# Head experts: the down products of both halves issued in one run at one unit

**Profile.** One profiled execution on the slowest core, in us unless ns is written; L12 is line 12 of the kernel. 1 busy time (PEld: TensorE's weight loads), 2 busy tenths in 40 slices (PEclk: granted clock), 3 DMA queues, 4 the chain that ended last, 5 costly groups with the idle time before them and its releaser, 6 DMA issues.

```text
span 1745.6 us, 44990 instructions
## 1 busy us (share of the span) xinstructions
PE 1508.3 (86%) x18392; PEld 923.6 (53%) x18392; DVE 1098.5 (63%) x2790; ACT 1255.9 (72%) x1537; POOL 353.3 (20%) x280
## 2 busy tenths in 40 slices
PE   3537987787789999999999999999988999999996
PEld 2436876676654545555454555445444555545553
DVE  6987245655554565667656465755578777778763
ACT  0453233443379999999999999999985677677664
POOL 7451754011050020201102020000001111221121
PEclk9767999998999999999999999999999999999998
DMA  8402112152233344434423343343200000000000
GB/s 306 149 1 68 52 55 65 49 127 58 56 86 74 72 105 92 93 84 91 95 65 80 91 105 90 74 90 68 83 4 1 7 1 7 7 7 7 7 1 13
DMA packets 71950, 112.75 MB, mean 65 GB/s; under 512 B 14656, under 2 KB 56896, under 8 KB 71360
## 3 DMA queue, kind: packets, MB, share of 16 engines
q1 hardware_dynamic: 65600, 95.09, 22.2%
q0 software_dynamic: 6144, 14.76, 2.7%
HBM read 41.36 MB, written 18.35 MB: 34 GB/s over the span
## 4 chain that ended last, share of the span: by engine, by line
PE 40%; ACT 23%; issue 14%; DVE 11%; POOL 1%; DVEq 1%; ACTq 0%; POOLq 0%
ACT C_probs L2195 20%; PE C_ps_s L1406 7%; PE C_ps_s L1415 7%; PE C_ps_s L858 6%; DVE C_den_t L2367 3%; PE C_ps_o L2090 3%; PE C_ps_o L1431 2%; PE C_ps_s L824 2%; PE C_ps_p L1396 2%; PE C_ps_s L2075 2%; ACT B_hidden L927 2%; PE C_ps_s L845 2%; POOL C_o_t L2240 1%; PE C_ps_s L813 1%; PE C_ps_p L2032 1%
## 5 line engine op out<-in xcount | busy, mean ns | idle before, releaser
L2195 ACT ACTIVATE C_probs<-C_ps_s 128x1024 f32<-128x1024 f32 x832 | 772.2, 1065 | 28.8 <-PE C_ps_s L2075 25.8
L2090 PE MATMUL C_ps_o<-C_probs,C_values 128*16 128x256 f32 x6656 | 440.0, 382 | 7.5 <-DVE C_o_t L2363 6.9
L1494 ACT ACTIVATE D_hidden<-C_ps_s,D_b_up 128x1024 f32<-128x1024 f32 x256 | 275.4, 1114 | 135.6 <-PE C_ps_s L1406 135.4
L2075 PE MATMUL C_ps_s<-C_queries,C_keys 32*128 32x256 f32 x3328 | 211.4, 328 | 26.8 <-ACT C_probs L2195 25.6
L2090 PEld LDWEIGHTS C_ps_o<-C_probs,C_values 128*16 128x16 f32 x6656 | 154.5, 95 | 145.8 <-ACT C_probs L2195 9.9
L2075 PEld LDWEIGHTS C_ps_s<-C_queries,C_keys 32*128 32x128 f32 x3328 | 126.8, 183 | 155.4 <-ACT C_probs L2195 117.7
L1406 PE MATMUL C_ps_s<-D_up_in,D_w_up_r 128*128 128x512 f32 x512 | 186.5, 446 | 2.0 <-ACT D_hidden L1494 2.0
L2240 POOL TENSOR_TENSOR C_o_t<-C_o_t,C_den_t 128x512 f32<-128x512 f32 x32 | 40.9, 1277 | 696.9 <-DVE C_den_t L2367 696.9
L858 PE MATMUL C_ps_s<-B_w_dn,B_hidden 128*128 128x128 f32 x736 | 100.5, 294 | 55.2 <-DVE B_unit_lo L1079 35.8
L1509 POOL TENSOR_TENSOR D_gated<-D_gated,D_gated 128x1024 f32<-128x1024 f32 x32 | 76.3, 2383 | 323.5 <-DVE D_gated L1634 323.5
L1415 PE MATMUL C_ps_s<-D_hidden,D_w_down 128*32 128x512 f32 x1024 | 137.7, 610 | 0.8 <-ACT D_hidden L1494 0.8
(11 more groups left out here) (309 smaller groups left out, 2302.2 us busy)
## 6 DMA issues: line engine op xcount, KB each, us to landing
C_keys<-C_k_hi SPq DMA_DIRECT2D x128, 200.1 KB, 4.1
C_ctx_t<-ctx_t_dram SPq DMA_DIRECT2D x16, 800.5 KB, 4.4
C_keys<-C_k_lo SPq DMA_DIRECT2D x64, 200.1 KB, 4.1
B_sorted_rows<-B_zeros SPq DMA_DIRECT2D x2, 2944.0 KB, 14.7
B_unit_in<-B_sorted_rows SPq DMA_DIRECT2D x46, 128.0 KB, 2.4
B_result_rows<-B_unit_out SPq DMA_DIRECT2D x46, 128.0 KB, 1.8
C_queries<-C_q_hi SPq DMA_DIRECT2D x128, 32.0 KB, 1.9
B_w_up<-L_ffn_w_up_dram SPq DMA_DIRECT2D x1, 2304.0 KB
```

Source lines behind the costliest of these rows:

```text
L1494: nc.scalar.activation(hidden[:, u % RING, :, :], ps_u[u % 2][:], ACT.Gelu, bias=b_up[:, u % PAIRS:u % PAIRS + 1]).then_inc(s_hid, 1)
L2075: m = T.matmul(ps_s[bank(k, 2 * step + j // 2)][:, j % 2, i, :], keys[rows, parity, g, kt * P:(kt + 1) * P], queries[rows, parity, g, :], ...
L2090: m = T.matmul(ps_o[32 * j:32 * j + 2 * DK, g % 2, :], values[:, parity, kt, g * HG + j, :], probs[:, slot(parity, 2 * step + j // 2), j % ...
L2195: nc.scalar.activation(probs[:, slot(parity, n)], ps_s[bank(k, n)][:], ACT.Exp, scale=SCORE_SCALE1).then_inc(s_exp, 1)
```

**Old kernel.**

- median of 3 executions: 1750.25 us
- profiled execution, its own time: 1747.45 us
- its span: 1745.6 us
- TensorE products, busy: 1508.3 us (86%)
- ScalarE, busy: 1255.9 us (72%)
- VectorE, busy: 1098.5 us (63%)
- GpSimd, busy: 353.3 us (20%)
- line 1406, up products: 512 products, 186.5 us
- line 1415, down products: 1024 records, 137.7 us

**Reference program.**

```python
h = x @ Wm + bm
t = h.reshape(bs * L_ * H, HD)            # HD = 16
logits = t @ expert_emb
w = softmax(logits)
topw, topi = top_k(w, 2)                  # of 16 experts
hmid = gelu(einsum('td,edi->tei', t, W1) + b1)     # 64 hidden numbers an expert
eo = einsum('tei,eio->teo', hmid, W2) + b2         # the down products
comb = (take_along_axis(eo, topi) * topw).sum(axis=1)
out = comb.reshape(bs, L_, d) @ Wo + bo
```

**Modification.** At unit 4v+5 TensorE issued the four down products of `s` = 0 and at unit 4v+6, behind that unit's up product and preparation product, the four of `s` = 1. Now all eight are issued at unit 4v+5. The waits ahead of them and the signal behind the last one are the same; VectorE's timetable is not changed.

```diff
-    DOWN_AT = timetable((4 * v + 5 + s, (v, s)) for v in range(QUADS) for s in range(2))
+    DOWN_AT = timetable((4 * v + 5, v) for v in range(QUADS))
...
-        def down(k, v, s):
-            if s == 0:
-                pe.wait_ge(s_hid, UNITS * k + 4 * v + 4)
-                wait(pe, s_read, QUADS * k + v)
-            for i in range(4):
-                m = T.matmul(ps_e[32 * i:32 * i + 32, s, :], w_down[:, v % EG * 4 + i, :],
-                             hidden[:, (4 * v + i) % RING, s, :], start=True, stop=True)
-            if s == 1:
-                m.then_inc(s_down, 1)
+        def down(k, v):
+            pe.wait_ge(s_hid, UNITS * k + 4 * v + 4)
+            wait(pe, s_read, QUADS * k + v)
+            for s in range(2):
+                for i in range(4):
+                    m = T.matmul(ps_e[32 * i:32 * i + 32, s, :], w_down[:, v % EG * 4 + i, :],
+                                 hidden[:, (4 * v + i) % RING, s, :], start=True, stop=True)
+            m.then_inc(s_down, 1)
...
-                for table, visit in ((DOWN_AT, down), (OUT_AT, out)):
-                    if u in table:
-                        what, of_before = table[u]
-                        if not of_before:
-                            visit(k, *what)
-                        elif not first:
-                            visit(k - 1, *what)
+                if u in DOWN_AT:
+                    v, of_before = DOWN_AT[u]
+                    if not of_before:
+                        down(k, v)
+                    elif not first:
+                        down(k - 1, v)
...
-            for s in range(2):
-                down(BLOCKS - 1, QUADS - 1, s)
+            down(BLOCKS - 1, QUADS - 1)
```

More of the change, by code:

```diff
@@ L1450, in experts @@
                         job(k + 1, 1 - parity, jobs_before(k) + n, kind, arg)
-                for table, visit in ((DOWN_AT, down), (OUT_AT, out)):
-                    if u in table:
-                        what, of_before = table[u]
-                        if not of_before:
-                            visit(k, *what)
-                        elif not first:
-                            visit(k - 1, *what)
+                if u in DOWN_AT:
[4 more added lines that the diff above has]
+                        down(k - 1, v)
+                if u in OUT_AT:
+                    what, of_before = OUT_AT[u]
+                    if not of_before:
+                        out(k, *what)
+                    elif not first:
+                        out(k - 1, *what)
                 if first:
```

**Outcome.** The changed kernel takes 1764.89 us (1761.51 to 1767.96) against 1750.25 us, each the median of five executions. The medians differ by 14.6 us, to the slower side; 15 us faster was forecast. The profiled execution took 1767.96 us, its span is 1766.2 us.

A forecast was written before the change was run, and what follows sets the result against it. TensorE was taken to bound the head experts; 0.3 us saved in each of 64 quadruples gave 19 us, less 4 us given back: 1750 - 15 = 1735 us, range 1723 to 1747, faster by over 0.5% with chance 0.73.

The forecast's parts named there:

- There TensorE sets the pace: In the last stage, the head experts, TensorE was taken as the bound; ScalarE's gelu was idle 130.0 us awaiting up products.
- the strongest way to the other side: In preparation-product units, VectorE's 0.7 us copy delays the next gate product in a third of quadruples: 1762 us; slower, chance 0.08.
- The 4 us taken off for ScalarE and VectorE together: Deduction from the head experts' 19 us saving, for ScalarE's four gelus in a row and VectorE holding up gate products.
- The saving of a change-over: Joining two down groups saves one switch to narrow products and back: 0.2 to 0.44 us a quadruple, taken as 0.3.
- with hardly any slack: After the 1.9 us run, ScalarE has four gelus in a row, 4.5 us, and the next ups barely keep ahead.
- VectorE's wait for the down products would mostly fall away: In the head experts, VectorE's 27.6 us wait for down products was expected to mostly vanish.
- the run's tail: In the joined down products, perhaps 0.1 us of the first group's tail would be hidden under the second.
- one way back: Slower up product behind a down group, 0.66 instead of 0.47 us; saving 0.19 us a quadruple was counted as sure.

**Why the prediction was wrong.**

The prediction was 1735 us, faster; the kernel went from 1750.25 to 1764.89 us.

The main cause is VectorE's place in the order. VectorE follows a fixed order: in every unit with a preparation product it copies that product, and only then multiplies the down results by the gates. Before, TensorE made the preparation product ahead of the second down group, so the copy was over when the down results came. With both groups ahead of it, the down results are ready, and VectorE waits for an up product (0.66 us) and the preparation product (0.48 us) and copies it (0.6 us) before it touches them. The next gate product waits behind that, and the next down run behind the gate product: a ring of 6.66 us, where a quadruple took 6.1 to 6.3 us in the same stretch before. With the gating put ahead of the copy and all else as changed, the time fell to 1.0021 of the kernel before, and a block from 55.36 to 53.66 us, against 53.48 before: 1.70 of the 1.89 us lost a block came back. With the old two groups and only the preparation product put behind them, the time rose to 1.0168 and a block to 57.57 us, 1.12 of these 4.09 us by a later exponential. So the order costs time without a long run, and most of the loss of the long run goes when the order is put right.

Step by step:

- "There TensorE sets the pace", the first step of the prediction, is the one that failed: it was taken to hold after the change, and the ring through VectorE was not summed. Of the chain before it was true for the most part, not throughout: between units 21 and 29 the chain already ran through VectorE (1504.41 to 1510.12 us, 5.7 us of a block), and around the exponential through ScalarE. The slowdown by VectorE's copy was named as the strongest way to the other side, with its mechanism right, but given a chance of 0.08. Its figure of 1762 us, against 1764.89 measured, is partly luck: it put 0.7 us on a third of the quadruples, where 0.34 to 0.44 us were lost in three of eight and 0.87 us in the one with the exponential, which it did not name. Two things in hand argued for a higher chance: weight loads of gate products already waited 28.2 us for VectorE, and the second down group lay over its copy of the preparation product.
- The 4 us taken off for ScalarE and VectorE together were far too little: VectorE's order cost 1.70 us a block and the exponential 0.88, over seven blocks with preparation products some 18 us.
- The saving of a change-over, 0.3 us a quadruple, was about right where nothing else binds: 0.28 us in the last block when the run was put one unit later, behind the next up product, and 0.15 to 0.24 us in two quadruples with the gating first (6.11 to 5.96, 6.22 to 5.98). Multiplying it by 64 was wrong. From unit 17 to 25 VectorE, which chooses experts in between, sets the pace once the gating is first: 6.39 and 6.45 us against 6.31 and 6.49 before, and nothing is saved.
- That ScalarE follows "with hardly any slack" was right, and the price too low. Once a block ScalarE runs an exponential with two table loads between two gelus, and TensorE waits for it. Before, the second down group was done in that wait and was free; in the joined run it stands ahead of it and costs 0.86 us a block. With the first quadruple split again, besides the gating first, that time came back (9.16 to 8.31 us), and only then was the kernel faster than before, 0.9978.
- In the last block, which has no preparation products, the changed kernel takes 5.97 us a quadruple where the one before took 5.74: there ScalarE's gelu of 1.12 us is in the chain right behind the run. A single quadruple split again in that block took 5.74 us, beside 5.96 for the joined ones. So there the length of the run does cost, 0.22 us a quadruple.
- That VectorE's wait for the down products would mostly fall away was half right, 27.6 to 12.5 us, and worth nothing: VectorE was late then for another reason. Its waits for four of the preparation products (turned inputs, logits, placed inputs, turned gates) rose from 34.0 to 65.8 us.

Per block, block times give the account: 1.70 us lost to VectorE's order, 0.88 us to the second group's place ahead of the exponential, and 0.7 us gained by the joined runs net of the rest. These are differences between the block times of four kernels, so they add up to the 1.89 us by construction. Of the gain, 0.66 us lie in one stretch, from unit 25 to 29 (6.65 us before, 5.99 with gating first and the first quadruple split). There TensorE used to wait for VectorE to split the gates of the next block, with one group ahead of that wait; with both ahead of it the time is filled. That was read from the chains. Two differences were not tried alone: this one, and why the stretch from unit 1 to 5 takes 0.4 us more with the gating first (7.23 to 7.62 us), where in the chain the copy that the projection needs follows the gating; the changed kernel without that order already takes 7.48 us there.

The Trainium skill, "Perfetto Trace Analysis", under "Matmuls", advises rotating independent products through different PSUM banks, so that emptying one overlaps the next products. The trace agrees on what a single shared bank costs: with the whole run behind the preparation product, 0.70 us of copy lay open between gate and preparation product.

The Trainium skill, "ScalarE: Activation LUTs", under "What ACT_TABLE_LOAD costs", gives about 1283 ns for a load. The trace agrees: 1.28 us each, two around every exponential. The same section counts a drain of about 1380 ns beside each load; the trace shows gaps of 0.02 us between gelu, load and exponential, and the measurement decides.

**What to carry to other kernels.**

A product that looks as if it interrupts a run may be covering another engine's handover; before joining runs, follow what the consumer does between the old places, in its program order, and sum the ring that closes through it. A saving per item counts only in the items where that engine ends last: take the stretches where another engine paces out of the multiplication. When an engine must wait for a long step elsewhere, work left for that wait is free; moved ahead of what starts that step, it costs its full length.

**What was not expected.**

Eight narrow products in one run (sixteen records) took 1.85 us against 0.99 us for four. So of the saving about 0.13 us comes from the run's tail and 0.19 us from one way back. With the run put one unit later, about 0.04 us of it went in the last block into the up product that stands directly ahead of the run there (0.50 and 0.53 us instead of 0.47); 0.28 us are left, as measured.

In the joined kernel ScalarE's detour of load, exponential and load took 3.24 us (1490.70 to 1493.94 us), 0.63 us of it the exponential itself. Before the change it took as long, 3.23 us; what changed is that the second group no longer lay under it.
